# Moving the attention half of a pipelined graph layer half a step earlier, with the score sum split between ScalarE and VectorE

## What was changed

Scores: ScalarE adds s_i to the rows of s_j (`add_si`), VectorE then adds the mask times -3e38 in one pass; the mask is kept as bytes and no longer scaled beforehand. `far`'s exponentials, their transposes and its aggregation come in step n, those of `nxt` having been made in the step before. h as rows goes to `hres`, and `r` is one buffer. In the diff's loop bodies, pieces under `c ==` follow the Gelus (ScalarE), the split (VectorE) or `w1` (TensorE) of that chunk.

```diff
-        masked = sb("masked", [P, ITEMS, GPI, P], BF16)
+        masked = sb("masked", [P, ITEMS, GPI, P], U8)
...
-        r = [sb(f"r{b}", [P, GPI, D]) for b in range(2)]
+        r = sb("r", [P, GPI, D])
+        hres = [sb(f"hres{b}", [P, GPI, D]) for b in range(2)]
...
+            def add_si(n, p):
+
+                act.wait_ge(s_copied, n + 1)
...
+                for q in range(GPI):
+                    rows_q = T[:, 0, q * P:(q + 1) * P] if isinstance(n, int) and n < 2 else t[:, :, q]
+                    nc.scalar.activation(t[:, :, q], rows_q, ACT.Identity, bias=ssc[:, p, q:q + 1]).then_inc(t_ready, 1)
...
             features(0)
             w1_hi_part(0, 0, KH)
+            add_si(0, 0)
             exps(0)
...
+            add_si(1, 1)
             features(2)
             exps(1)
             store_sj(2, 2)
+            copy_eT(1)
             load_sj(2)
+            features(3)
+            add_si(2, 0)
...
-                    if c == 0 and nxt is not None:
-                        copy_eT(nxt)
+                    if c == 0 and far is not None:
+                        exps(far)
                     if c == 1:
-                        if input_group(l, i, 3) is not None:
-                            features(input_group(l, i, 3))
...
-                    if c == 2 and far is not None:
-                        exps(far)
-                    if c == 3:
+                    if c == 2 and nxt is not None:
+                        normalise1(nxt)
+                    if c == 3 and last is not None:
+                        store_sj(last, group(l, i, 3))
+                    if c == 4:
                         if nxt is not None:
-                            normalise1(nxt, 1 - p)
-                    if c == 4:
+                            affine_h(nxt, layer(l, i, 1), 1 - p)
                         if last is not None:
-                            store_sj(last, group(l, i, 3))
+                            load_sj(last)
+                    if c == 5:
+                        if input_group(l, i, 4) is not None:
+                            features(input_group(l, i, 4))
...
-                    if c == 5:
-                        if nxt is not None:
-                            affine_h(nxt, layer(l, i, 1), 1 - p)
+                    if c == 6:
+                        if far is not None:
+                            copy_eT(far)
                         if last is not None:
-                            load_sj(last)
+                            add_si(last, 1 - p)
...
-            def scale_mask(n):
-                dve.wait_ge(mask_done, n + 1)
-                nc.vector.tensor_scalar(masked[:, n, :, :], masked[:, n, :, :], -BIG, None, ALU.mult).then_inc(mask_ready, 1)
...
-                for q in range(GPI):
-                    rows = T[:, 0, q * P:(q + 1) * P] if isinstance(n, int) and n < 2 else t[:, :, q]
-                    nc.vector.scalar_tensor_tensor(
-                        out=t[:, :, q], in0=rows, scalar=ssc[:, p, q:q + 1],
-                        in1=masked[:, g, q, :], op0=ALU.add, op1=ALU.add).then_inc(t_ready, 1)
...
+            def mask_leaky_max(n, g, l):
...
+                nc.vector.scalar_tensor_tensor(out=t[:, :, :], in0=masked[:, g, :, :].rearrange("p q j -> p j q"),
+                                               scalar=-BIG, in1=t[:, :, :], op0=ALU.mult,
+                                               op1=ALU.add).then_inc(max_steps, 1)
...
                     if c == 0:
                         if nxt is not None:
                             reciprocal(nxt)
+                            residual(nxt, group(l, i, 1))
+                            statistics1(nxt)
...
+                            dots(last, group(l, i, 3), layer(l, i, 3), range(1))
...
+                            aggregate1(nxt)
...
+                            dots(last, group(l, i, 3), layer(l, i, 3), range(1, GPI))
...
-                        if far is not None:
-                            scores(far, group(l, i, 2), p, layer(l, i, 2))
                     if c == 1:
                         if prev is not None:
                             residual2(prev, 1 - p)
-                        if nxt is not None:
-                            residual(nxt, group(l, i, 1), 1 - p)
-                            statistics1(nxt, 1 - p)
+                            statistics2(prev, 1 - p)
...
+                    if c == 4:
...
+                            h_rows(nxt, 1 - p, layer(l, i, 1))
+                        if last is not None:
+                            copy_s(last, group(l, i, 3), 1 - p, layer(l, i, 3))
...
                     if c == KH - 1:
...
-                            h_rows(nxt, 1 - p, layer(l, i, 1))
+                        if last is not None:
+                            mask_leaky_max(last, group(l, i, 3), layer(l, i, 3))
...
+            transpose_e(1)
+            aggregate(1, 1)
...
                     w1(n, p, l, c, first)
-                    if c == 0 and nxt is not None:
-                        transpose_e(nxt)
+                    if c == 6 and far is not None:
+                        transpose_e(far)
+                    if c == KH - 1 and far is not None:
+                        aggregate(far, group(l, i, 2))
...
-                    if c == 1 and nxt is not None:
-                        aggregate(nxt, group(l, i, 1))
-                    if c == 5 and nxt is not None:
-                        transpose_h(nxt, 1 - p)
+                    if c == 4 and nxt is not None:
+                        transpose_h(nxt)
```

More of the change, by code:

```diff
@@ L12 @@
 I32 = mybir.dt.int32
+U8 = mybir.dt.uint8
 P = 128
@@ L541, in _, with dots @@
             dve.wait_ge(s_id, 5)
-            def dots(m, g, l):
+            def dots(m, g, l, qs=range(GPI)):
                 if l:
@@ L548, in dots @@
                     dve.wait_ge(s_rows2, 16 * 6)
-                for q in range(GPI):
+                for q in qs:
                     if l == 0:
@@ L592, in copy_s @@
                 nc.vector.tensor_scalar(ssc[:, p, :], sij[:, g, 0:GPI], ab[:, l:l + 1], None, ALU.add).then_inc(s_copied, 1)
[L594 to L602, removed]
-                    rows = T[:, 0, q * P:(q + 1) * P] if isinstance(n, int) and n < 2 else t[:, :, q]
-                    nc.vector.scalar_tensor_tensor(
-                        out=t[:, :, q], in0=rows, scalar=ssc[:, p, q:q + 1],
-                        in1=masked[:, g, q, :], op0=ALU.add, op1=ALU.add).then_inc(t_ready, 1)
-            def leaky(n):
+            def mask_leaky_max(n, g, l):
+                if l == 0:
+                    dve.wait_ge(mask_done, n + 1)
                 dve.wait_ge(t_ready, GPI * (n + 1))
+                nc.vector.scalar_tensor_tensor(out=t[:, :, :], in0=masked[:, g, :, :].rearrange("p q j -> p j q"),
+                                               scalar=-BIG, in1=t[:, :, :], op0=ALU.mult,
+                                               op1=ALU.add).then_inc(max_steps, 1)
+                dve.wait_ge(max_steps, 3 * n + 1)
                 nc.vector.scalar_tensor_tensor(out=t[:, :, :], in0=t[:, :, :], scalar=SLOPE, in1=t[:, :, :],
                                                op0=ALU.mult, op1=ALU.max).then_inc(max_steps, 1)
-            def minus_max(n):
-                dve.wait_ge(max_steps, 2 * n + 1)
+                dve.wait_ge(max_steps, 3 * n + 2)
                 nc.vector.tensor_reduce(negm[:, :], t[:, :, :].rearrange("p j q -> p q j"), AX_X, ALU.max,
@@ L621, in reciprocal, with residual @@
                 nc.vector.reciprocal(rden[:, :], den[:, :]).then_inc(rden_ready, 1)
-            def residual(n, g, p):
+            def residual(n, g):
                 dve.wait_ge(rden_ready, n + 1)
                 after(dve, ht_psum, KD * n)
-                after(dve, x2_done, n - 1)
+                after(dve, hres_steps, 2 * n)
                 for q in range(GPI):
@@ L714, in input_moments @@
                 aggregate0(n)
[L716 to L720, removed]
             input_moments(0)
@@ L724, in _ @@
             minus_mean(0)
-            scale_mask(0)
             dve.wait_ge(s_const, 16 * CONSTS)
             dots(0, 0, 0)
-            scores(0, 0, 0, 0)
+            copy_s(0, 0, 0, 0)
             input_moments(1)
             mask(1)
+            mask_leaky_max(0, 0, 0)
             minus_mean(1)
-            scale_mask(1)
+            dots(1, 1, 0)
+            copy_s(1, 1, 1, 0)
             reciprocal(0)
-            residual(0, 0, 0)
-            statistics1(0, 0)
+            residual(0, 0)
+            statistics1(0)
             dve.wait_ge(bn1, GPI)
             aggregate1(0)
-            dots(1, 1, 0)
             input_moments(2)
@@ L741, in _ @@
             minus_mean(2)
-            scale_mask(2)
-            scores(1, 1, 1, 0)
+            mask_leaky_max(1, 1, 0)
             dots(2, 2, 0)
+            copy_s(2, 2, 0, 0)
             input_moments(3)
             mask(3)
-            scale_mask(3)
```

(21 more changed lines are left out.)

67 lines of the change are left out of this document (36 added, 31 removed).

## What the kernel has to compute

```python
h = jnp.maximum(_layernorm(x, axis=-1), 0.0)
...
for l in range(3):
    si = x @ attn_w[l, :d]
    sj = x @ attn_w[l, d:]
    scores = si[:, :, None] + sj[:, None, :] + attn_b[l]
    scores = jnp.where(scores >= 0, scores, 0.2 * scores)
    scores = jnp.where(mask, scores, -jnp.inf)
    attn = jax.nn.softmax(scores, axis=-1)
    agg = jnp.einsum('bij,bjd->bid', attn, x)
    h = layernorm(x + agg, g1[l], beta1[l])
    ff = jax.nn.gelu(h @ W1[l] + b1[l], approximate=False) @ W2[l] + b2[l]
    x = layernorm(h + ff, g2[l], beta2[l])
...
x = x + gnn(h, adj)
```

## The kernel as it stood

| | |
|---|---|
| time, median of 3 | 1390.35 us (1389.5 to 1390.51) |
| profiled execution, its own time | 1388.28 us |
| its span | 1386.3 us |
| PE busy | 1259.2 us (91%), 7880 matmuls |
| DVE busy | 1258.3 us (91%) |
| ACT busy | 990.4 us (71%) |
| POOL busy | 552.8 us (40%) |
| chain that ended last | DVE 49%, issue 21%, PE 16%, ACT 10% |

### Its profile

How to read it: one execution, slowest core, us unless ns; L and a number is a source line. 1 busy time by engine, 2 the same in 40 slices (tenths; PEclk the granted TensorE clock), 3 DMA queues, 4 the chain that set the end, 5 groups by cost and what they waited for, 6 DMA issues and landing times.

```text
span 1386.3 us, 26643 instructions
## 1 busy us (share of the span) xinstructions
PE 1259.2 (91%) x7880; PEld 1116.0 (80%) x7880; DVE 1258.3 (91%) x3123; ACT 990.4 (71%) x1758; POOL 552.8 (40%) x541
## 2 busy tenths in 40 slices
PE   1799989998999989999999999998999998999997
PEld 1688878887888878888888888887888878888886
DVE  6899999999999999989998998999889898899877
ACT  3777887778777876776677677776766677666673
POOL 3353334333433343333234333333455344554453
PEclk9899999999999999999999999999999999999999
DMA  6211111011200012000000000000112111111102
GB/s 182 60 33 45 41 33 36 30 53 30 99 9 8 16 30 91 8 15 8 8 8 15 8 8 17 9 9 9 46 39 68 38 38 38 45 58 48 38 31 76
DMA packets 58474, 51.30 MB, mean 37 GB/s; under 512 B 13616, under 2 KB 51376, under 8 KB 58416
## 3 DMA queue, kind: packets, MB, share of 16 engines
q1 hardware_dynamic: 44880, 38.17, 8.9%
q10 hardware_dynamic: 13536, 12.42, 3.3%
HBM read 42.09 MB, written 8.48 MB: 36 GB/s over the span
## 4 chain that ended last, share of the span: by engine, by line
DVE 49%; issue 21%; PE 16%; ACT 10%; DVEq 3%; ACTq 1%; DMA 1%; POOL 0%; SPq 0%
DVE Glo L649 8%; PE F L925 8%; DVE junk L556 6%; DVE r L659 5%; PE U L900 5%; DVE st L638 4%; DVE st L676 4%; DVE t L604 3%; DVE F L670 3%; DVE t L611 2%; DVE ssc L592 2%; DVE r L631 2%; ACT Ghi L481 2%; ACT G L479 2%; ACT Hhi L454 2%
## 5 line engine op out<-in xcount | busy, mean ns | idle before, releaser
L925 PE MATMUL F<-W2hi,Ghi 128*128 128x256 f32 x1536 | 440.7, 287 | 64.6 <-DVE Glo L649 60.7
L479 ACT ACTIVATE G<-U,b1c 128x512 f32<-128x512 f32 x384 | 264.5, 689 | 312.5 <-PE U L900 299.6
L925 PE MATMUL F<-W2hi,Glo 128*128 128x256 f32 x1536 | 429.9, 280 | 0.0
L925 PE MATMUL F<-W2lo,Ghi 128*128 128x256 f32 x1536 | 429.8, 280 | 0.0
L925 PEld LDWEIGHTS F<-W2hi,Ghi 128*128 128x128 f32 x1536 | 290.1, 189 | 103.1 <-DVE Glo L649 69.3
L649 DVE TENSOR_TENSOR Glo<-G,Ghi 128x512 fp32r<-128x512 f32 x288 | 227.5, 790 | 82.3 <-ACT Ghi L481 70.8
L925 PEld LDWEIGHTS F<-W2lo,Ghi 128*128 128x128 f32 x1536 | 290.9, 189 | 11.6
L925 PEld LDWEIGHTS F<-W2hi,Glo 128*128 128x128 f32 x1536 | 291.2, 190 | 0.0
L900 PE MATMUL U<-Hhi,W1hi 128*128 128x512 f32 x768 | 259.5, 419 | 19.6 <-ACT Ghi L481 19.3
L481 ACT ACTIVATE Ghi<-U,b1c 128x512 fp32r<-128x512 f32 x384 | 263.1, 685 | 0.0
L900 PE MATMUL U<-Hhi,W1lo 128*128 128x512 f32 x768 | 240.5, 395 | 0.0
(11 more groups left out here) (67 smaller groups left out, 1814.2 us busy)
## 6 DMA issues: line engine op xcount, KB each, us to landing
xin<-in_x_dram SPq DMA_DIRECT2D x32, 512.0 KB, 3.8
t<-sj_dram ACTq DMA_DIRECT2D x46, 256.0 KB, 3.2
out_dram<-xs SPq DMA_DIRECT2D x15, 512.0 KB, 4.6
adjin<-in_adj_dram SPq DMA_DIRECT2D x16, 256.0 KB, 3.9
W1raw<-in_L_gnn_W_dram SPq DMA_DIRECT2D x3, 1024.0 KB, 8.3
W2raw<-in_L_gnn_W_dram SPq DMA_DIRECT2D x3, 1024.0 KB, 10.8
rows<-in_L_gnn_attn_w_dram SPq DMA_DIRECT2D x3, 256.0 KB, 5.0
rows<-in_L_gnn_g_dram SPq DMA_DIRECT2D x6, 128.0 KB, 4.8
```

The source lines that it names most:

```text
L479: nc.scalar.activation(G[:, c % 2, :], U[:, c % 2, :], ACT.Gelu, bias=b1c[:, l, c:c + 1]).then_inc(gelu_done, 1)
L925: last = nc.tensor.matmul(F[:, p, b, d0:d0 + D], g[:, toks], w[:, c, :], start=(c == 0 and q % PER == 0 and at_ == 0), stop=(c == KH - 1 a ...
```

## A guess before measuring

VectorE and TensorE were taken to bind together in the middle layer. From 1390 us, 50 us won in the layers and 6 us lost net at the start gave about 1346 us, range 1322 to 1386.

## Timing with the edit

Run time stayed within half a per cent, down by 0.22%.

| | before | after |
|---|---|---|
| time, median of 11 runs | 1390.35 us | 1387.47 us |
| span of the profiled execution | 1386.3 us | 1385.3 us |
| layer 0: first Gelu of step 0 to that of step 16 | 440.6 us | 454.4 us |
| layer 1: step 16 to step 32 | 434.0 us | 434.2 us |
| layer 2: step 32 to step 47 | 431.2 us | 404.8 us |

The ratio to the kernel before is 0.9978, with a 95% interval of 0.9969 to 0.9987: a gain of 0.2%, where 3.2% was forecast. The times of the Gelus are read from both traces. They add up: the start is 11.4 us later, layer 0 is 13.8 us longer, layer 1 0.1 us longer, and layer 2 26.4 us shorter; the sum is -1.0 us, as the spans say. So this is no change without effect. One layer gained what the start and another layer lost.

A forecast was written before the change was run, and what follows sets the result against it.

The forecast's parts named there:

- the balance for VectorE: VectorE per step: four sums (1.6 us) and 0.2 us waiting removed, one 0.69 to 1.07 us pass added; 0.7 to 1.1 saved.
- Splits in time: Before VectorE's first split: five microseconds of scores leave, dots and residual come; with two chunks to spare, splits come in time.
- The idle time to be won: TensorE in the middle layer: about 1.3 us idle a step, the most the change can return without shortening TensorE's work.
- Layer by layer: Gains: 1.2 us a step in 33 steps of layers 1 and 2, 40 us; 0.7 us in 14 of layer 0, 10 us.
- The start: Before ScalarE's first Gelu (48.62 us): second group's aggregation, s_j load, features(3) and an addition now precede it, about 9 us lost.
- Three microseconds back in the last steps: At the kernel's end: the last steps return 3 us of the about 9 us lost at the start.
- The strongest way to slower: ScalarE's additions and exponentials make TensorE wait for U and eT, 1.5 us a step; about 1412 us; slower overall 0.13.

## Afterwards

### Why the prediction was wrong

It forecast 1346 us (1322 to 1386), faster with a chance of 0.81. The direction held by 0.2%; the size did not. The measured time is 1387.47 us, ratio 0.9978 [0.9969, 0.9987].

**The main cause.** At its new place in VectorE's list the leaky pass (the multiplication and maximum over the 128x512 scores) starts just behind GpSimd's last split of the step, in 36 of 48 groups by 0.01 to 0.23 us, and is held until that split ends. It takes 1.76 us (median of 48) where it took 0.69 us before. When GpSimd alone was made to start that split after the leaky pass, with nothing else changed, the leaky pass took 0.69 us again and the kernel 1347.00 us: 40 of the missing 41 us.

**The step that failed** is the balance for VectorE, 0.7 to 1.1 us saved in a step. It set the four sums with s_i and mask (1.6 us) against a mask pass priced from 0.69 to 1.07 us. The mask pass was priced rightly at its upper bound, 1.06 us. But the leaky and other passes were carried to the new order at the durations that they had in the old one, and the leaky pass grew by 1.1 us. VectorE's busy time fell by 0.4 us a step. Passes that are held behind GpSimd count as busy time, and the trace of before has such passes too (the copy of s_i, 128x4 elements, took 1.2 us). The balance had no term for which GpSimd pass runs beside which pass of VectorE.

**Splits in time.** The forecast let the scores leave the place before the first split and dots and residual come there, with two chunks to spare. The change puts the second residual and its statistics there too (1.23 and 1.42 us), which was overlooked: the diff above prints the line `if c == 1:` over them as kept, but the change takes it out. TensorE's wait for splits rose from 15.6 to 20.1 us in 360 us of layer 0 and from 6.8 to 8.8 us in 260 us of layer 1; it fell only in layer 2, from 27.5 to 11.5 us in 320 us. Yet the long list was not the main cause: with those two passes behind the split, layer 1 fell from 27.36 to 26.28 us a step, but ScalarE's features then waited for VectorE in layer 0, and the total was 1381.66 us. With GpSimd's split held back the same three stretches had 7.9 us, none and 0.6 us of this wait, the long list notwithstanding.

**The idle time to be won.** The forecast read 28.1 us of waiting for splits in 600 us, 1.3 us a step, as the middle layer's. But 257 of those 600 us lie in layer 2, where the wait was longest. In layer 1 alone it was 0.7 us a step (6.8 us in 260 us). The rest of TensorE's 1.3 us of idle time there is mostly its wait for the second Gelu, 0.6 us a step, and that stays in every version that was run.

**The wait for the additions**, 1.5 us a step of VectorE's time, was not forecast either. By itself it does no harm in layer 1: it stayed in full in the kernel of 1347.00 us, whose layer 1 steps take 26.26 us, as short as in any run, to within 0.16 us. Whether it costs something in layer 0, where VectorE is busiest, no run here separates. Additions made 0.6 us sooner let the leaky pass start ahead of GpSimd, but GpSimd's next split then held another VectorE pass (1.51 us for 0.42), and the kernel took 1384.82 us.

**Layer by layer.** Forecast were 0.7 us a step less in layer 0 and 1.2 us less in layers 1 and 2. Measured in the steady steps were 1.3 more in layer 0, 0.4 more in layer 1 and 1.9 less in layer 2. With the hold removed they are 0.6, 0.7 and 2.9 less. So layer 0 met its number once the hold was gone. Part of what it had lost was TensorE's clock, for which the forecast had no term: five steps there, each with a stretch at the lower clock, took 30.0 us and those between them 28.7 us. Layer 1 had only 0.8 us to give, about its wait for splits. Layer 2 gained for a reason that the forecast did not have: in the old order GpSimd's final addition of x (2.85 us) held VectorE's pass for h as rows (3.42 us for 1.21), TensorE waited and lost clock there, and the old kernel without that addition took 1364.37 us. In the new order that pass comes earlier, and leaving the addition out gains only 0.3 us a step.

That the kernel of 1347.00 us meets the 1346 us of the forecast is therefore partly chance. Its terms are 12 us lost at the start and 6, 12 and 35 us won in the three layers, and not 6 lost and 50 won. The sum also counted 33 steps in layers 1 and 2, which have 32; that is 1 us.

**The start** was forecast as 9 us and is 11.4 us: the first Gelu moved from 48.6 to 60.1 us. Three microseconds back in the last steps were forecast: the last step but one took 23.0 us for 25.2, which is counted in layer 2 above, and from the first Gelu of the last step to the end both kernels take about 31.9 us.

**The strongest way to slower** was ScalarE's additions making TensorE wait for U and eT, 1412 us. Not so: with the new scores alone, all additions on ScalarE, the kernel took 1359.20 us, and with all of the change and GpSimd's split held back 1347.00 us. TensorE waited long for eT only where the additions were moved one chunk sooner, ahead of the Gelu of c = 6 and of the copy of eT (1461.35 us), and there because ScalarE stood still for up to 3.4 us until VectorE had copied s_i.

**The two halves.** The new order alone, with the sums left on VectorE, took 1363.45 us; the new scores alone (additions on ScalarE), in the old order, 1359.20 us; both together 1387.47 us. In the first VectorE neither waits for additions nor makes a mask pass; in the second the scores come after the pass for h, so the additions are ready. There the mask pass is held (1.93 us for 1.06), and layer 1 gains because the copy of s_i was moved as well and is no longer held (0.22 us for 1.26). Only together do the wait, the mask pass and the held leaky pass stand in one row behind the sixth split.

### What to carry to other kernels

When a reordering moves a pass of VectorE with two inputs in SBUF, price it by what GpSimd runs at its new place, and look for the same pass having two durations in the rows of before; that can be the mark of a hold, and it stands in no list of waits. Deciding which of the two starts first costs one semaphore wait and was worth 40 us here, nearly as much as the whole change was expected to bring. A hold can also move: starting one pass sooner only made GpSimd hold another. Two changes that each gain may cancel, so run each alone before both are judged.

### What the runs showed of the hardware

A VectorE pass with both inputs in SBUF that starts during a GpSimd pass ended 0.5 to 1.1 us after GpSimd's, each a little less than its own length: the leaky pass took 1.82 us for 0.69, the mask pass 2.03 for 1.06, the pass for h 3.42 for 1.21, a split 2.49 for 0.69. Where the leaky pass started 0.1 us ahead, it took 0.69 us and GpSimd's split 1.75 us for 1.30. The Trainium skill states such a rule in "SBUF — State Buffer", section "Who interferes with whom": a VectorE instruction with two SBUF inputs contends with a GpSimd instruction that reads SBUF, and the one that comes second waits until the first is through. The traces agree. Passes with one operand in PSUM (1.24 and 1.66 us under a GpSimd addition) and the maximum with its one input (1.08 us) were not lengthened. The strided leaky pass was held as well (2.13 us for 1.08), so its form made no escape.

The copy of s_i, 128x4 elements from one tile with an added constant, took 1.26 us beside a GpSimd pass and 0.22 us away from one: a small instruction can wait as long as a large one.

A pass over the same 512 elements a partition costs 1.06 us when it reads its mask at a step of 128 bytes, and the maximum, at a step of four elements, 1.07 us, against 0.69 us for the contiguous leaky pass when it runs free and 1.08 us for the leaky pass at a step of four elements.

In layer 2 of the kernel before, and in layer 0 of the kernel after, TensorE also lost clock. Windows of 2 us in the kernel before (busy us of PE, PEld, DVE, ACT, POOL; granted clock, DMA share, GB/s):

```profile
1142.00:1144.00 2.00, 1.33 (x6) 0.75 (x4) 2.00 (x11) 0.99 (x2) 0.90 (x2) 1.00 0.00 0
1144.00:1146.00 2.00, 0.50 (x4) 0.51 (x5) 1.86 (x8) 2.00 (x5) 0.19 (x1) 1.00 0.04 1
1146.00:1148.00 2.00, 2.00 (x12) 2.00 (x12) 2.00 (x6) 1.38 (x3) 1.02 (x2) 0.54 0.00 0
```

TensorE was busy 0.50 of 2 us, waiting for splits, and then was granted 0.54 of its clock, near the lower of its two levels. Steps of layer 2 with such a stretch took 29.9 to 31.2 us and those without 25.2 to 29.0 us; in the changed kernel the clock stayed at 1.00 in layer 2 and most steps took 27.4 us. In its layer 0 it was the other way round:

```profile
241.00:243.00 2.00, 0.36 (x3) 0.36 (x4) 2.00 (x6) 1.51 (x4) 0.00 (x0) 1.00 0.00 0
243.00:245.00 2.00, 2.00 (x12) 2.00 (x11) 2.00 (x9) 0.89 (x2) 1.21 (x2) 0.53 0.04 1
```

Five steps there had such a stretch and took 29.9 or 30.0 us, and the two between them 28.7 us. The kernel before had none between 100 and 480 us, at 28.2 us a step, and none was left when GpSimd's last split was held back, at 27.6 us. So the hold cost more than its own length where it also made TensorE wait and lose clock; the two shares were not separated.
